# Reloading expert weights when a scatter lands, in a one-core kernel of gated cross-attention and routed experts

### What does this kernel compute?

```python
x = x + tanh(g_xattn[0]) * xattn(layernorm(x), ctx, mask, Wq, Wk, Wv, Wo)   # (4, 1024, 256)
x = x + tanh(g_ffn[0]) * ffn(layernorm(x), Wr, W1, b1, W2, b2)

def ffn(x, Wr, W1, b1, W2, b2):        # E=48, S=4, D=M=256, K=64
    xf = x.reshape(-1, D)
    vals, idx = top_k((xf @ Wr.T).T, 128)              # per expert
    w = softmax(vals, axis=-1)
    xg = xf[idx]                                        # (48, 128, 256)
    h = gelu(einsum('ecd,esdm->ecsm', xg, W1) + b1[:, None])
    y = einsum('ecsm,esmk->ecsk', h, W2) + b2[:, None]
    y = y.reshape(E, 128, D) * w[..., None]
    return zeros_like(xf).at[idx.reshape(-1)].add(y.reshape(-1, D))
```

### What does the change do?

SyncE's queue waited, before each reload, until the first product of the buffer's old expert was done (for W1) and then until its second product was done (for W2). Now it waits until the second product is done and until a given scatter has landed: reload number i, counted from 0, waits for i * 8 // 7 + 1 landed scatters. W1 and W2 then follow each other without a wait between them.

```diff
+SPREAD = 8, 7
...
             for e in range(W, E):
 
-                sp.wait_ge(s["h_ps"], 2 * (e - W) + 2)
+                sp.wait_ge(s["y2_ps"], e - W + 1)
+                sp.wait_ge(s["scattered"], 16 * ((e - W) * SPREAD[0] // SPREAD[1] + 1))
                 load_w1(e)
-                sp.wait_ge(s["y2_ps"], e - W + 1)
                 load_w2(e)
             sp.wait_ge(s["out_stored"], 16 * 2 * B)
```

### Where does the old version spend its time?

One profiled execution on the slowest core, in us unless ns is written; L12 is line 12 of the kernel. 1 busy time (PEld: TensorE's weight loads), 2 busy tenths in 40 slices (PEclk: granted clock), 3 DMA queues, 4 the chain that ended last, 5 costly groups with the idle time before them and its releaser, 6 DMA issues. The chain is left out here.

```text
span 685.4 us, 14911 instructions
## 1 busy us (share of the span) xinstructions
PE 577.6 (84%) x4510; PEld 505.2 (74%) x4510; DVE 391.5 (57%) x1284; ACT 304.1 (44%) x879; POOL 260.5 (38%) x440
## 2 busy tenths in 40 slices
PE   5789999999999999985000699998998889899992
PEld 3668888888888888873000599997998878789991
DVE  3657679999999999999997022221222121222221
ACT  0346666666666666662002244442343333334441
POOL 3446621111111111112120755554665555557632
PEclk9689999999999999995555699998999999999997
DMA  8990000200020002000911299999898988963322
GB/s 237 360 356 18 17 17 17 78 17 15 15 77 15 15 15 77 15 17 16 323 54 46 72 295 285 282 276 253 227 289 249 254 228 235 239 166 55 57 31 23
DMA packets 79704, 91.35 MB, mean 133 GB/s; under 512 B 8453, under 2 KB 53158, under 8 KB 79654
## 3 DMA queue, kind: packets, MB, share of 16 engines
q1 hardware_dynamic: 67455, 76.88, 35.3%
q0 software_dynamic: 10752, 12.64, 10.9%
q10 hardware_dynamic: 1447, 1.18, 0.8%
HBM read 75.21 MB, written 15.47 MB: 132 GB/s over the span
## 5 line engine op out<-in xcount | busy, mean ns | idle before, releaser
L965 ACT ACTIVATE probT<-score_ps,b1T 128x128 f32<-128x128 f32 x384 | 109.8, 368 | 191.0 <-PE score_ps L1171 191.0
L1171 PE MATMUL score_ps<-xT,w 128*128 128x128 f32 x1024 | 135.9, 288 | 0.5 <-DVE xT L823 0.5
L1171 PEld LDWEIGHTS score_ps<-xT,w 128*128 128x128 f32 x1024 | 129.6, 202 | 2.3 <-DVE xT L823 0.9
L840 DVE TENSOR_SCALAR x<-bank,meta 128x256 f32<-128x256 f32 x48 | 23.2, 483 | 173.4 <-DMA out_dram<-x,meta 152.1
L459 POOL DMA_INDIRECT out_dram<-x,meta x48 | 77.6, 1616 | 102.8 <-DVE x L840 72.8
L1060 PE MATMUL score_ps<-kblk,qT 128*128 (+3 forms) x256 | 80.0, 452 | 1.9 <-DVE prob L630 1.3
L386 POOL TENSOR_SCALAR ln_var<-ln_mv 128x1 f32<-128x1 f32 x64 | 14.1, 221 | 173.4 <-DVE ln_mv L681 146.5
L1106 PE MATMUL score_ps<-proj,probT 124*128 (+4 forms) x640 | 74.3, 273 | 0.0
L1106 PEld LDWEIGHTS score_ps<-proj,probT 124*128 124x128 f32 (+1 forms) x640 | 74.0, 192 | 0.1
L1060 PEld LDWEIGHTS score_ps<-kblk,qT 128*128 128x128 f32 x256 | 44.5, 197 | 25.7 <-issue 18.8
L441 POOL DMA_INDIRECT meta<-table,slot_of x48 | 47.4, 988 | 32.5 <-DMA table<-prob 18.1
(11 more groups left out here) (180 smaller groups left out, 983.2 us busy)
## 6 DMA issues: line engine op xcount, KB each, us to landing
w<-in_L_ffn_W_dram SPq DMA_DIRECT2D x160, 256.0 KB, 4.3
xall<-in_L_ffn_W_dram SPq DMA_DIRECT2D x60, 256.0 KB, 4.1
proj<-in_L_ffn_W_dram SPq DMA_DIRECT2D x20, 256.0 KB
xall<-in_x_dram SPq DMA_DIRECT2D x8, 512.0 KB, 10.4
normed<-x SPq DMA_DIRECT2D x32, 128.0 KB, 1.7
out_dram<-xall SPq DMA_DIRECT2D x8, 512.0 KB, 3.4
table<-prob ACTq DMA_DIRECT2D x2, 384.0 KB, 4.9
meta<-table,slot_of POOLq DMA_INDIRECT x48, 4.1
```

The source lines that it names most:

```text
L965: act.activation(hT[:, e % 2, m, :], h_psum[e % 2][:, m, :], ACT.Gelu, bias=b1T[:].rearrange("p n c -> p (n c)")[:, NM * e + m:NM * e + m + 1]
L1171: mm = pe.matmul(h_psum[e % 2][:, m, :], w1[e % W][:, sl, k, c::2], xgT[:, e % 2, k, :], start=(k == 0), stop=(k == KC - 1))
```

### How long did it take before?

| what | before |
|---|---|
| median time of 3 runs | 690.11 us (685.38 to 691.1) |
| profiled execution | 687.16 us, span 685.4 us |
| TensorE busy | 577.6 us (84%) |
| VectorE, ScalarE, GpSimd busy | 391.5, 304.1, 260.5 us |
| DMA in the chain that ended last | 29%, of it 28% `out_dram<-x,meta` |
| HBM read, written | 75.21 MB, 15.47 MB |

### Did it help?

Change in run time: +4.0%.

The changed kernel took 715.16 us (711.8 to 718.71) beside 687.75 us of the kernel before in the same runs: 1.0403 times as long, 95% interval 1.0316 to 1.049. It is slower by 4%. The span of the profiled execution went from 685.4 to 717.0 us; the changed kernel's, at 718.71 us, was the slowest of its four.

A forecast was written before the change was run, and what follows sets the result against it. The prediction took the chain of scatters to bound the expert loop: 36 steps with a reload at about 6.65 us and 11 without at 4.87 make 293 us against 279.9, 13 more, so 703 us, range 684 to 714.

The forecast's parts named there:

- the scatter chain sets the end: Expert loop: each scatter is issued only after the one before has landed; 47 steps took 279.9 us before the change.
- the landing is a bad moment for a reload: Expert loop: reloads starting with the next scatter lengthen its step, 6.78 us in the late stretch against 6.03 in the middle.
- the cost of a step with a reload: Expert loop, 36 of 47 steps: about 6.65 us each, estimated between 6.47 and 6.78.
- no reload queues behind another any more: Reloads in the expert loop: reason given for putting a step at about 6.65 us, below 6.78.
- pulls upward: Reloads in the expert loop: W2 following W1 at once, within the scatter, pulls toward the upper figure; no size given.
- the thinning is harmless: Expert loop: 36 steps carry a reload and 11 carry none; no cost was given to spreading the reloads.
- weights would not be late: Reloads in the expert loop: reload 35 leaves at landing 40 and serves expert 47, so no delay was expected.
- The rival to the forecast: Expert loop: cleared queues give 6.03 us per step with a reload, 9 us less, 681 us; faster by over 1%: 0.2.

### Why the prediction named the right mechanism and missed the size

**The main cause.** The wait for a landing ties nearly every reload to the moment at which the next scatter starts too: W1 leaves 0.7 us ahead of the scatter's issue, and the two share the DMA engines. The loop's end hangs on the scatters, each of which waits for the landing of the one before. A step, from the issue of one scatter to that of the next, takes 7.14 us with a reload, where the kernel before took 6.47 in the mean. With that wait taken out of the changed kernel, and its later start of W1 and its single burst of W1 and W2 kept, the kernel took 682.88 us instead of 715.16, 0.9966 times the kernel before (0.9929 to 1.0003). With the thinning and the burst kept, but the reloads released by a product of TensorE in mid-step, it took 687.2 us. In these two kernels the scatters whose reload had left 2.9 us or more ahead of them had steps of 5.25 us in the mean (14 of them), and those whose reload left between 1.7 us ahead and 0.7 us behind had 7.36 (24), where no other reload left nearby.

**That the scatter chain sets the end** was right. From the issue of the first scatter to that of the last, the changed kernel takes 311.8 us instead of 279.9, 31.9 us more, beside 31.6 us more in the span. When half of W1 alone was reloaded, the steps fell to TensorE's own 5.45 us, the chain became TensorE's, and the time 661.2 us.

**That the landing is a bad moment for a reload** was right in direction. The prediction read it from the late stretch of the kernel before (529 to 604 us), where reloads had drifted to the landing and a step took 6.78 us, and from the middle stretch (475 to 529 us), at 6.03; with every reload at a landing it took 7.14.

**The step that failed is the cost of a step with a reload**: put at 6.65 us, with 6.78 as the upper figure, and measured at 7.14 in the mean of 36. That is 36 x 0.49 = 17.6 us; the 11 steps without a reload took 4.98 instead of 4.87 us, 1.2 us more. Together they are the 19 us between the 293 us forecast for the 47 steps and the 311.8 measured in the profiled execution. The loss forecast at 13 us was 27.4 (715.16 against 687.75). The median time, 715.16 us, came out 12 us above the 703 forecast and just above the range of 684 to 714: the forecast started from a median 3 us above the profiled execution of the kernel before (690.11 against 687.16), and the changed kernel's profiled execution lay 3.6 us above its median.

Two things were wrong in that term. First, the argument "no reload queues behind another any more" was taken as a gain that pulls the figure below 6.78. By these traces the empty queue is a loss: in the first microsecond behind two landings in a row the changed kernel's DMA engines are 0.30 and 0.04 busy, because the next reload may not start before the landing, and between 470 and 630 us they are busy for 0.71 to 0.78 of the time, where the kernel before has 0.88 to 0.91 from 470 to 590. Of both kernels, one stretch (the last two columns are the mean busy share of the DMA engines and GB/s; the kernel before, then the changed one):
```profile
510.00:550.00 40.00, 35.07 (x319) 31.81 (x318) 8.23 (x26) 14.86 (x52) 21.62 (x19) 1.00 0.91 253
...
510.00:550.00 40.00, 33.97 (x306) 30.79 (x306) 7.98 (x24) 13.07 (x47) 20.77 (x18) 1.00 0.78 220
```
Alone, a scatter shows its bytes only some 3 us behind the landing. In the middle stretch of the kernel before, reloads under way used all of that time; in the changed one its first microsecond goes by nearly unused. With the wait for the landing taken out, the engines were 0.86 to 0.93 busy from 470 to 590 us again.

Second, the late stretch was not yet the new phase. There W2 left 4.6 us behind W1; now it leaves 1.8 us behind it, into the same scatter. The prediction said that this pulls upward and gave it no price. With W2 left out the step falls from 7.14 to 6.59 us, 0.55 us for 0.26 MB; with W2 moved to some 4.6 us behind the landing, the steps from 512 to 653 us, with W1 still at the landing in nearly all of them, took 6.86 us where they had a reload, against 7.15 for the same steps of the changed kernel and close to the 6.78 of the kernel before. So of the 0.49 us, 0.13 is what the forecast took off the 6.78 us, and 0.29 is W2's place; the rest, some 0.07 us, is left without a cause. Both kernels took 699 us (698.6 and 699.08), 16 to 17 us less than the changed one; in the second, W1 was also off the landing in the early part, so that not all of its 16 us are W2's.

**That the thinning is harmless** (36 reloads spread over 41 landings) was assumed and holds: with a reload at each of 36 landings in a row the kernel took 712.75 us, its steps with a reload 7.00 us. That weights would not be late holds: in the changed kernel's trace no wait of TensorE in the loop ends on a reload. The rival to the forecast, that one reload per landing clears the queues and brings steps of 6.03 us, didn't come about, for the reason above.

**What stays open** is how the DMA engines share their time between the two queues. A step grew by 0.55 us for W2's 0.26 MB, less than the 0.9 us that these bytes take at the 0.28 MB per us that the kernel before moved from 400 to 470 us; a scatter thus neither waits for the whole burst nor is free of it. The page "DMA: Bandwidth & Descriptors" of the Trainium skill, section "Queues, rings and completion order", says that each DMA engine takes turns between the queues that have work for it, packet by packet. That fits the 0.55 us, and the scatters that, before the change, landed in 4.2 to 7.9 us when they were issued between 400 and 467 us, while reloads kept the engines 0.95 to 1.00 busy; no run here shows the single turns.

### What carries over to other kernels?

When a chain of small dependent transfers sets the pace, ask of each bulk transfer which event releases it: the event that also starts the next link of the chain was a bad one here, since both then shared the engines, and the engines stood nearly idle behind the next event. A reload that left some 3 us ahead of the scatter lengthened its step much less; one that left close to its issue did so whatever had released it. Less load in the mean said little: one step in eight was spared its reload and the others grew longer, and a shift within the step at the same rate took back 28 us.

A stretch of the old profile in which the phases happen to coincide with the new ones is a good row for a forecast, but only after each of the parts (here W2) has been checked to stand where it will stand.

### What did the runs show of the hardware?

In the changed kernel, an indirect scatter of 128 rows of 1 KB that met no reload landed 3.7 to 3.9 us after its issue on GpSimd in eight of ten cases (4.7 and 5.0 in the other two). With a 1.31 MB reload issued 0.7 us ahead of it, it took 5.8 to 7.1 us, and with 1 MB, in the kernel without the reload of W2, mostly 5.2 to 7.2.

Reloads released in mid-step gave alternating landings (7.0, 5.0, 7.0, 4.8 us in four scatters in a row): they did not spread their cost evenly, but spared the scatters that they led by 2.8 us or more and lengthened those that they led by 0.4 to 1.2 us.
